# Two expert layers on one core: zeroing on GpSimd, expert registers read a step ahead, gates by tanh, one-value lists, routed transposes one tile further ahead

### What is the reference?

```python
def _L0_xattn_ref(hidden_states, token_ids, Wg, Wu, Wd):   # Wg = Wu = Wd = ctx, 4 x 256 x 256
    expert_ids = jnp.minimum(tid // tokens_per_expert, E - 1)
    for e in range(E):
        g = jax.nn.silu(jnp.einsum('bsd,fd->bsf', hidden_states, Wg[e]))
        u = jnp.einsum('bsd,fd->bsf', hidden_states, Wu[e])
        y = jnp.einsum('bsf,df->bsd', g * u, Wd[e])
        out = jnp.where((expert_ids == e)[..., None], y, out)

def _L0_ffn_ref(x, sw1, sw2, sw3, ew1, ew2, ew3, wr):      # 8 experts, top 2, hidden size 341
    shared = jax.nn.silu(x @ sw1.T) * (x @ sw3.T) @ sw2.T
    top_p, top_i = jax.lax.top_k(jax.nn.softmax(x @ wr.T, axis=-1), 2)
    gates = top_p / jnp.sum(top_p, axis=-1, keepdims=True)   # as one weight per expert
    h = jax.nn.silu(jnp.einsum('bsd,ehd->bseh', x, ew1)) * jnp.einsum('bsd,ehd->bseh', x, ew3)
    return shared + jnp.einsum('bsed,bse->bsd', jnp.einsum('bseh,edh->bsed', h, ew2), gates)

x = x + _L0_xattn_ref(_layernorm(x), itok, ctx, ctx, ctx)
x = x + _L0_ffn_ref(_layernorm(x), ...)
```

### What does the change do?

The zeroing of `aux` goes from VectorE's loop to GpSimd, ahead of its gathers; for that the raw first-layer weights are loaded into `xa` and not into `aux`, and the gathers into `xa` wait until these are split. GpSimd issues one row gather per step and not two. TensorE reads a main tile's expert at the end of the step before. The gates, before from an exponential and a reciprocal, come from tanh of half the logit difference, computed on ScalarE within the shared tiles. The lists that the matmuls invert hold one float16 number per token (its index) in place of two bfloat16 numbers (tile and place). In the routed loop each tile's input transposes, with their two register reads, their copy and their low half, stand a tile earlier, behind the products of an older tile; the gathers are issued four ahead.

```diff
-        valn = sb("valn", [P, TT, 2], bf16)
+        number = sb("number", [P, C])
...
-        col_list = sb("col_list", [P, TT, 2, COLS], bf16)
-        place_no1 = sb("place_no1", [P, COLS])
+        in_col = sb("in_col", [P, TT, COLS], f16)
+        col_list = sb("col_list", [P, TT, COLS], f16)
         src1 = sb("src1", [P, COLS], u32)
         cmp1 = sb("cmp1", [P, TT, NF])
...
         first_rows = aux[:, :].rearrange("p (t d) -> p t d", t=TT)
-        raw = aux[:, :].rearrange("p (k n) -> p k n", k=KD)
+        raw = xa[:, :, :].rearrange("p (k t) d -> p k (t d)", k=KD)
...
-
-        half = aux[:, :].bitcast(bf16)
+        place1 = rows[:, 2:4, :].rearrange("p a d -> p (a d)").bitcast(f16).rearrange("p (c n) -> p c n", n=P)
+
+        half = aux[:, :].bitcast(f16)
         place2 = half[:, 0:C * P].rearrange("p (c n) -> p c n", n=P)
         at_ = C * P
         tile1h = half[:, at_:at_ + C * RT].rearrange("p (c r) -> p c r", c=C)
         at_ += C * RT
-        tokens = half[:, at_:at_ + C * 2 * RT].rearrange("p (c v r) -> p c v r", c=C, v=2)
-        at_ = (at_ + C * 2 * RT) // 2
+        tokens = half[:, at_:at_ + C * RT].rearrange("p (c r) -> p c r", c=C)
+        at_ = (at_ + C * RT) // 2
...
-        inv1 = ps[:, 7, 64:64 + 2 * COLS].rearrange("p (v r) -> p v r", v=2)
-        inv2 = ps[:, 7, 128:128 + 2 * RT].rearrange("p (v r) -> p v r", v=2)
+        inv1 = ps[:, 7, 64:64 + COLS]
+        inv2 = ps[:, 7, 128:128 + RT]
...
             pool.iota(col_tile[:, NF:], [[1, TT]], base=0, channel_multiplier=0, **one).then_inc(s_const, 1)
-            pool.iota(valn[:, :, 0:1], [[1, TT], [0, 1]], base=0, channel_multiplier=0, **one).then_inc(s_const, 1)
-            pool.iota(valn[:, :, 1:2], [[0, TT], [0, 1]], base=0, channel_multiplier=1, **one).then_inc(s_const, 1)
+            pool.iota(number[:, :], [[P, C]], base=1, channel_multiplier=1, **one).then_inc(s_const, 1)
...
             pool.memset(base[:, 0:1], 0.0).then_inc(s_const, 1)
 
...
 
-            pool.wait_ge(s_const, 1)
+            pool.memset(aux[:, :], 0.0).then_inc(s_zero, 1)
             pool.wait_ge(s_src1, 1)
             for s in range(3):
                 gather_x(s)
             for i in range(-3, NS + 2):
                 scales(i)
-                for s in (2 * i + 9, 2 * i + 10):
-                    if s < NS:
-                        gather_x(s)
+                if i == -3:
+                    pool.wait_ge(s_ctxlo, CE)
+                if i + 6 < NS:
+                    gather_x(i + 6)
                 if OWN <= i + 1 < AHEAD:
                     low(i + 1)
 
...
                 pool.wait_ge(s_h2st[p], 16 * (TT // 2))
-            for k in range(FIRST, FIRST + 3):
+            for k in range(FIRST, FIRST + NG):
                 gather(k)
             add_shared(2)
             add_shared(3)
             pool.wait_ge(s_slots, 2)
-            for k in range(FIRST + 1, NK):
-                if k + 2 < END and k + 2 >= FIRST + 3:
-                    gather(k + 2)
-                if not shared(k - 3):
-                    put(k - 3)
+            for k in range(FIRST - 2, END + 2):
+                if FIRST + NG <= k + 6 < END:
+                    gather(k + 6)
+                if not shared(k - 2):
+                    put(k - 2)
             for r in range(TT):
                 pool.wait_ge(s_total, r + 1)
...
             def ffn(k):
-                if FIRST <= k < NK:
+                if k < NK:
                     silu2(k)
-                if k + 1 < NK:
-                    input_high(k + 1)
                 if FIRST <= k - 1 < NK:
                     hidden_high(k - 1)
                 if not shared(k - 2):
                     take_y(k - 2)
+                if k + 2 < NK:
+                    input_high(k + 2)
 
             for i in range(-2, NS):
...
             silu2(2)
+            act.wait_ge(s_lead, 1)
+            act.activation(expo[:, :], expo[:, :], ACT.Tanh, scale=0.5).then_inc(s_exp, 1)
             input_high(3)
             take_shared(1)
             silu2(3)
...
-            act.wait_ge(s_lead, 1)
-            act.activation(expo[:, :], expo[:, :], ACT.Exp).then_inc(s_exp, 1)
-            act.activation(warm[:, :], part[:, :], ACT.Silu)
-            for k in range(FIRST - 1, NK + 2):
+            input_high(FIRST)
+            input_high(FIRST + 1)
+            high(AHEAD)
+            for k in range(FIRST, NK + 2):
                 ffn(k)
-                if AHEAD <= AHEAD + k - (FIRST - 1) < NU:
+                if AHEAD + k - (FIRST - 1) < NU:
                     high(AHEAD + k - (FIRST - 1))
 
...
                                        over_t(col_tile[:, :], COLS), ALU.is_equal))
-                dve.tensor_tensor(col_list[:, :, :, :], in_col[:, :, :].unsqueeze(2).to_broadcast([P, TT, 2, COLS]),
-                                  valn[:, :, :].unsqueeze(3).to_broadcast([P, TT, 2, COLS]), ALU.mult).then_inc(s_col, 1)
+                dve.tensor_tensor(col_list[:, :, :], in_col[:, :, :], token[:, :].unsqueeze(2).to_broadcast([P, TT, COLS]),
+                                  ALU.mult).then_inc(s_col, 1)
                 dve.tensor_copy(tb[:, :], col_tile[:, 0:NF]).then_inc(s_tb, 1)
                 dve.wait_ge(s_inv1, 1)
-                link(dve.tensor_copy(place_no1[:, :], inv1[:, 1, :]))
-                dve.scalar_tensor_tensor(src1[:, :], inv1[:, 0, :], float(P), place_no1[:, :], ALU.mult,
-                                         ALU.add).then_inc(s_src1, 1)
+                dve.tensor_copy(src1[:, :], inv1).then_inc(s_src1, 1)
 
             def fix_masks():
...
             def ffn(k):
-                if k + 1 < NK:
-                    input_low(k + 1)
+                if k < NK:
+                    hidden(k)
                 if FIRST <= k - 1 < NK:
                     hidden_low(k - 1)
-                if FIRST <= k < NK:
-                    hidden(k)
+                if k + 2 < NK:
+                    input_low(k + 2)
...
-                    dve.memset(aux[:, :], 0.0).then_inc(s_zero, 1)
                 if 0 <= i + 1 < OWN:
                     low(i + 1)
...
-                dve.tensor_tensor(tokens[:, :, 0, :], tile1h, iota[:, 1:C + 1].unsqueeze(2).to_broadcast([P, C, RT]),
-                                  ALU.mult)
-                dve.tensor_scalar(tokens[:, :, 1, :], tile1h, part[:, 0:1], None, ALU.mult).then_inc(s_tokens, 1)
+                dve.tensor_tensor(tokens, tile1h, number[:, :].unsqueeze(2).to_broadcast([P, C, RT]),
+                                  ALU.mult).then_inc(s_tokens, 1)
 
             def slots():
                 dve.wait_ge(s_inv, 1)
-                tile_no, place_no = inv2[:, 0, :], inv2[:, 1, :]
-                link(dve.tensor_scalar(tok[:, :], place_no, -float(P), None, ALU.add))
-                link(dve.scalar_tensor_tensor(tok[:, :], tile_no, float(P), tok[:, :], ALU.mult, ALU.add))
+                link(dve.tensor_scalar(tok[:, :], inv2, -1.0, None, ALU.add))
                 link(dve.tensor_scalar(second[:, :], tok[:, :], float(T), -float(T), ALU.is_ge, ALU.mult))
                 dve.scalar_tensor_tensor(src[:, :], tok[:, :], 0.0, second[:, :], ALU.max, ALU.add).then_inc(s_slots, 1)
-                link(dve.scalar_tensor_tensor(off[:, :], tile_no, 0.5, spare[:, :, :].rearrange("p a b -> p (a b)")[:, 0:RT],
+                link(dve.scalar_tensor_tensor(off[:, :], inv2, 0.5, spare[:, :, :].rearrange("p a b -> p (a b)")[:, 0:RT],
                                               ALU.is_lt, ALU.mult))
...
                 dve.wait_ge(s_exp, 1)
-                link(dve.tensor_scalar(gate[:, 1, :], expo[:, :], 1.0, None, ALU.add))
-                link(dve.reciprocal(gate[:, 0, :], gate[:, 1, :]))
-                dve.tensor_tensor(gate[:, 1, :], expo[:, :], gate[:, 0, :], ALU.mult).then_inc(s_gate, 1)
+                dve.tensor_scalar(gate[:, 1, :], expo[:, :], 0.5, 0.5, ALU.mult, ALU.add)
+                dve.tensor_scalar(gate[:, 0, :], expo[:, :], -0.5, 0.5, ALU.mult, ALU.add).then_inc(s_gate, 1)
 
             def finish(r):
...
             tile_experts()
             hidden_low(3)
-            for k in range(FIRST - 1, NK + 2):
+            input_low(FIRST)
+            input_low(FIRST + 1)
...
                 ffn(k)
-                if AHEAD <= AHEAD + k - FIRST < NU:
+                if AHEAD + k - FIRST < NU:
                     low(AHEAD + k - FIRST)
...
 
+            def expert1(s):
+                if s == NF:
+                    pe.wait_ge(s_te1, 1)
+                experts1[s] = pe.value_load(te1[0:1, s - NF:s - NF + 1], min_val=0, max_val=CE - 1)
+
...
                     pe.wait_ge(s_hid1, s - 1)
-                if main(s):
-                    if s == NF:
-                        pe.wait_ge(s_te1, 1)
-                    experts1[s] = pe.value_load(te1[0:1, s - NF:s - NF + 1], min_val=0, max_val=CE - 1)
                 attend(up1(s), inT_hi, inT_lo, s, s_U1)
...
                 for c in range(C):
```

(37 more changed lines are left out.)

### What did one profiled run look like?

One profiled execution on the slowest core, in us unless ns is written; L12 is line 12 of the kernel. 1 busy time (PEld: TensorE's weight loads), 2 busy tenths in 40 slices (PEclk: granted clock), 3 DMA queues, 4 the chain that ended last, 5 costly groups with the idle time before them and its releaser, 6 DMA issues.

```text
span 208.8 us, 3918 instructions
## 1 busy us (share of the span) xinstructions
PE 160.8 (77%) x1132; PEld 146.5 (70%) x1132; DVE 117.0 (56%) x333; ACT 97.4 (47%) x217; POOL 110.2 (53%) x148
## 2 busy tenths in 40 slices
PE   4313686778988896476999999999999999998200
PEld 3302485767988794365899899998998989998200
DVE  5865477576775788005757466474633424246940
ACT  4331547477965323625466566665435435342000
POOL 3279885768893116701275666656655431310770
PEclk9999999999999999969999999999999999999955
DMA  5822553225622700213266665662222421018620
GB/s 159 251 78 68 153 161 102 67 77 153 196 77 87 212 3 25 68 36 92 67 159 189 158 188 160 148 195 76 75 79 75 119 72 64 28 50 264 214 100 25
DMA packets 15313, 23.85 MB, mean 114 GB/s; under 512 B 2336, under 2 KB 10912, under 8 KB 15296
## 3 DMA queue, kind: packets, MB, share of 16 engines
q1 hardware_dynamic: 12176, 15.10, 25.1%
q0 software_dynamic: 3120, 8.52, 13.3%
HBM read 18.51 MB, written 5.11 MB: 113 GB/s over the span
## 4 chain that ended last, share of the span: by engine, by line
PE 63%; POOL 11%; DVE 9%; issue 7%; ACT 5%; DMA 1%; POOLq 1%; DVEq 0%
PE ps L961 49%; PE ps L968 10%; POOL xa L361 4%; POOL out L443 2%; POOL less L383 2%; DMA rows<-in_x,src 1%; POOL shift L385 1%; POOL rstd L384 1%; PE ps L1013 1%; PE ps L1032 1%; DVE hidT_lo L746 1%; PE ps L1126 1%; ACT silu L508 1%; DVE inT_lo L741 1%; DVE stats L661 1%
## 5 line engine op out<-in xcount | busy, mean ns | idle before, releaser
L961 PE MATMUL ps<-w_hi,inT_hi 128*128 (+2 forms) x146 | 49.2, 337 | 12.5 <-DVE inT_lo L741 6.4
L961 PE MATMUL ps<-w_lo,inT_hi 128*128 (+2 forms) x146 | 47.3, 324 | 0.0
L961 PE MATMUL ps<-w_hi,inT_lo 128*128 (+2 forms) x146 | 47.1, 322 | 0.0
L741 DVE TENSOR_TENSOR inT_lo<-ps,inT_hi 128x256 fp32r<-128x256 f32 x31 | 13.1, 424 | 56.1 <-ACT inT_hi L502 56.1
L961 PE MATMUL ps<-w_hi,hidT_hi 128*128 (+1 forms) x115 | 37.3, 325 | 5.8 <-DVE hidT_lo L746 2.5
L961 PEld LDWEIGHTS ps<-w_hi,inT_hi 128*128 128x128 f32 x146 | 28.7, 197 | 16.1 <-issue 13.9
L508 ACT ACTIVATE silu<-ps 128x342 f32<-128x342 f32 x31 | 14.2, 458 | 44.4 <-PE ps L961 42.1
L961 PE MATMUL ps<-w_lo,hidT_hi 128*128 (+1 forms) x115 | 32.8, 285 | 0.0
L961 PE MATMUL ps<-w_hi,hidT_lo 128*128 (+1 forms) x115 | 32.7, 285 | 0.0
L961 PEld LDWEIGHTS ps<-w_lo,inT_hi 128*128 128x128 f32 x146 | 29.0, 199 | 0.1
L961 PEld LDWEIGHTS ps<-w_hi,inT_lo 128*128 128x128 f32 x146 | 28.9, 198 | 0.0
(11 more groups left out here) (161 smaller groups left out, 275.5 us busy)
## 6 DMA issues: line engine op xcount, KB each, us to landing
stage<-in_w SPq DMA_DIRECT2D x18, 342.0 KB, 3.3
stage<-in_w SPq DMA_DIRECT2D x9, 384.0 KB, 3.6
aux<-in_ctx SPq DMA_DIRECT2D x4, 256.0 KB, 3.9
h_rows<-h SPq DMA_DIRECT2D x8, 128.0 KB, 2.3
rows<-h_rows SPq DMA_DIRECT2D x8, 128.0 KB, 2.1
aux<-expert_rows_by_choice SPq DMA_DIRECT2D x4, 256.0 KB, 4.9
stage<-expert_rows_by_choice SPq DMA_DIRECT2D x4, 256.0 KB, 5.1
rows<-h_rows,src POOLq DMA_INDIRECT x23, 3.4
```

Source lines behind the costliest of these rows:

```text
L741: dve.tensor_tensor(inT_lo[:, par(k), :], ps_in[:, 0:D], inT_hi[:, par(k), :].bitcast(fp32), ALU.subtract).then_inc(s_lo, 1)
L961: last = pe.matmul(out, a, b, start=first and q == 0, stop=q == n - 1)
```

### What were the times without the change?

| what | value |
|---|---|
| time, median of 3 | 211.54 us (211.14 to 211.58) |
| profiled execution: own time / span | 210.68 us / 208.8 us |
| busy share: TensorE / VectorE / ScalarE / GpSimd | 77% / 56% / 47% / 53% |
| TensorE busy, 20 to 50 us | 22.1 of 30 us |
| TensorE busy, 80 to 90 and 90 to 100 us | 4.2 and 8.0 of 10 us |
| TensorE busy, 130 to 190 us | 59.4 of 60 us |
| granted TensorE clock, 90 to 100 us / mean | 0.84 / 0.968 |

### What was predicted before the run?

It took TensorE as busy throughout behind 100 us and gains to lie in three stretches no full engine bounds. Terms of 2.7 + 5.0 - 1.5 + 2 + 2.5 + 1.5 + 1.5 + 0.5 = 14.2 us, from 211.5, gave about 197.5 us, range 194 to 202.

### Did it help?

The kernel now needs 7.4% less time.

The changed kernel takes 196.25 us (median of 4) against 211.34 us for the kernel before (median of 4): the ratio is 0.9265, with a 95% interval of 0.921 to 0.9319. That is 15.1 us faster. One of the four executions of the changed kernel took 389.15 us; it counts in the median and is left out of the ratio; the other three took 194.78, 196.14 and 196.35 us. The profiled execution took 196.35 us with a span of 194.5 us, 14.3 us less than the span before.

A forecast was written before the change was run, and what follows sets the result against it.

The forecast's parts named there:

- The start of the routed tiles: Start of routed tiles: moving tanh frees 2.5 us of table loads, avoiding the lower clock 1.5, transposing further ahead 1.5.
- the low clock behind them: First routed products: twelve took 3.69 us against 2.15 for the next, at granted clock 0.84; 1.5 us to gain.
- low halves that an earlier transpose hides: Next two routed tiles: each waits over 1 us for its low half; transposing a tile further ahead saves 1.5 us.
- Nothing is taken from the busy routed loop: Behind 100 us: TensorE is busy throughout, so no gain was counted there.
- The first layer: First layer: moved clear 2.7 us, one gather a step 5.0, expert register read ahead 2, less 1.5 for leftover gathers.
- the 9.7 us of the single terms: First layer before the charge: clear moved 2.7 us, second gathers removed 5.0 us, expert register read ahead 2 us.
- the charge for the gathers that now come later: Later first-layer steps: leftover gathers land beside GpSimd's weight halves, charged as a loss of 1.5 us.
- One-value lists and the shorter slot chain: Lists that the matmuls invert, and the slot chain: together a gain of 0.5 us.
- The way to end slower: Routed loop: hidden transposes lose cover, 0.7 us in each of 23 tiles, about 213.5 us; slower given 0.03.

### Why was the prediction right in size, and where its terms were not?

The forecast was 197.5 us (194 to 202), from 14.2 us of gain; 15.1 us were measured. (The terms add up to 14.2 us, which from 211.5 us gives 197.3.) That the sum came out is luck: two parts of it missed by about 4 us each, in opposite directions. In the profiled executions, 14.3 us apart, 6.1 us were won at the start of the routed tiles, 4.1 us in the first layer and 4.0 us in the routed loop. The main cause is the first of these: two table loads on ScalarE and the lower clock behind them, worth 3.6 us when put back alone, and transposes that stand a tile further ahead.

**The start of the routed tiles, forecast 5.5 us, came out near it.** It was put together of 2.5 us for two table loads, 1.5 us for the low clock behind them, and 1.5 us for low halves that an earlier transpose hides. The traces give 6.1 us. With the two table loads put back alone the kernel took 199.85 us, and the stretch grew by 3.7 us (forecast 4.0): the first products waited 2.6 us longer and took 3.60 us for twelve, not 2.15, at a granted clock of 0.63 and 0.52. With the transposes put back to their old place alone it took 202.01 us, and the stretch grew by 2.1 us (forecast 1.5). This is the largest part of the gain, and its cause is shown: ScalarE was changing tables while the first routed rows waited for it.

**"Nothing is taken from the busy routed loop" failed.** TensorE shows as busy throughout, and the forecast put the loop at no gain for that reason. The 23 steps from the fourth routed tile on went from 3.70 to 3.52 us each, 4.0 us in all. The trace before already held the hint: routed tiles spent 0.74 us on five transposes, the shared ones, which read no registers, 0.55 us. With the old order of transposes and reads the step was 3.70 us and the kernel took 202.01 us; with the same order of transposes but the register reads elsewhere it was 3.56 us and 197.92 us, and the five transposes took 0.55 us, not 0.74; with the reads behind the long products but the row transposes elsewhere it was 3.52 us and 196.09 us. What cost the time is the two together: two register reads directly in front of the transposes of the gathered rows.

**The first layer, forecast 8.2 us net, gave 4.1 us.** The mechanisms agree with the rows, though no run puts the clear, the second gather of a step or the early register read back alone: the scale step of 2.99 us beside VectorE's clear took 0.26 us, one gather stands between two scale steps, and the 0.79 us of issue at the register read fell to 0.14 us. By the sixth tile 7.6 us were won, not the 9.7 us of the single terms. The rounds before it took 3.58, 3.50 and three times 2.92 us and hold another limit: the chain of waits runs there through Silu, statistics, low half and products, and in the first two the products go at the slow rate (six take 1.28 us, not 0.71). The term that was mis-sized most is the charge for the gathers that now come later, beside GpSimd's weight halves: 1.5 us were set, 3.4 us were given back. With the last two taken off GpSimd (those rows loaded by the sync engine, without their ordering) the kernel took 192.06 us, and the stretch from the sixth tile on was 3.6 us shorter. In the changed kernel GpSimd's queue held up one scale step until 38.0 us, TensorE worked 1.6 us of 5, and then ran at a granted clock of 0.50 for another 5 us, which the charge left out. The late step cost 2.4 us (6.01 against 3.65 us from the sixth to the seventh Silu), and the next one, at the lower clock, 1.1 us (4.72 against 3.63). That second part comes and goes: with only the routed loop's order changed and the same late step, the next one took 3.62 us at a granted clock of 0.66. A 2.49 us addition on VectorE in the same place looked like the cause; made short (0.33 us) it left the scale step as late, 4.10 us behind the sixth Silu against 4.26.

**One-value lists and the shorter slot chain, forecast 0.5 us, gave nothing that shows at the tiles.** The gain was 4.24 us at the first layer's last tile; the row numbers of the slots start 4.36 us earlier, and the fourth shared tile 4.14 us earlier. This is one execution of each, and no run tests it.

**The way to end slower, 0.7 us exposed in each of 23 tiles in front of the hidden transposes, did not come up.** TensorE is idle 0.9 us in front of all 115 of them together, 1.4 us before: the hidden values of the older tile are there in time.

### What carries over to other kernels?

A full engine in the busy column can still hold stalls of a tenth of a microsecond in every round: compare the same group of operations in two kinds of tiles before writing "nothing to take here". In this kernel two register reads cost TensorE 0.14 to 0.18 us where they stood with the transposes of gathered rows behind long products, and nothing measurable elsewhere in the routed loop; in the first layer a read in front of products that had just got their operand went with 0.79 us of issue, against 0.14 us without it, though no run isolates that. Reading a tile ahead took both away. Work that is moved to an idle stretch of one engine must be followed to the step where that engine gets full: a late step costs its own wait, here 2.4 us, and can then cost the lower clock of TensorE, here up to 1.1 us more, where 1.5 us had been set for both.

### What did the runs show of the hardware?

- A TensorE that worked 1.6 us of 5 was granted 0.50 of its clock in the next 5 us, while it was busy throughout; with 4.3 us of work in the same windows it kept 1.00. With 1.96 us of 5 in another run it was granted 0.66 in the next 5. The same group of six products took 1.28 us at the low level and 0.71 us at the high one.
- The granted clock of the view is not enough by itself: from 20 to 25 us of the changed kernel it reads 1.00, and six products took 1.28 us there too, as at the low level. Start-to-start times of the products tell.
- A two-column addition on VectorE took 2.49 to 2.50 us in five kernels, ending as GpSimd's weight half ended, and 0.16 us where GpSimd was idle at its start or only just done; as two one-column additions it took 0.33 us beside the same GpSimd work. That VectorE waits for GpSimd in this form is what these rows suggest; it was not measured by itself.
- Two register reads and the transposes that wait for gathered rows left TensorE's step at 3.52 and 3.56 us when they stood apart, and made it 3.70 us when they stood together behind twelve long products. Why the two add up so was not settled.
- Tanh behind Silu needed no table load, while the exponential and the Silu after it needed one each, 1.28 us.
